# A written table of steps for every engine, in place of a greedy scheduler, in a two-layer audio tower on eight cores

**Profiler page.** One profiled execution on the slowest core, in us unless ns is written; L12 is line 12 of the kernel. 1 busy time (PEld: TensorE's weight loads), 2 busy tenths in 40 slices (PEclk: granted clock), 3 DMA queues, 4 the chain that ended last, 5 costly groups with the idle time before them and its releaser, 6 DMA issues. The chain is left out here.

```text
span 299.5 us, 6322 instructions; the slowest of 8 cores (289.4 to 299.5 us)
## 1 busy us (share of the span) xinstructions
PE 262.7 (88%) x2318; PEld 181.6 (61%) x2318; DVE 222.6 (74%) x655; ACT 194.6 (65%) x330; POOL 64.2 (21%) x129
## 2 busy tenths in 40 slices
...
GB/s 143 65 0 44 160 212 167 283 181 1 2 2 0 2 1 2 1 2 0 2 0 1 0 74 109 129 0 2 100 74 139 2 0 2 3 2 34 1 33 38
DMA packets 10627, 15.10 MB, mean 50 GB/s; under 512 B 1270, under 2 KB 8420, under 8 KB 10596
## 3 DMA queue, kind: packets, MB, share of 16 engines
...
## 5 line engine op out<-in xcount | busy, mean ns | idle before, releaser
L1230 ACT ACTIVATE probs<-st 125x500 f32<-125x500 f32 x168 | 91.3, 586 | 36.5 <-PE st L955 34.4
L1541 DVE CUSTOM_DVE_ANT_0 bank<-bank,causal 125x500 f32<-125x500 f32 (+1 forms) x128 | 77.0, 626 | 15.4 <-PE bank L935 14.6
L935 PE MATMUL bank<-kp,qp 96*125 96x250 bf16 (+1 forms) x384 | 70.0, 276 | 7.8 <-DMA kp<-spread 5.4
L955 PE MATMUL st<-qp,kp 108*125 108x250 bf16 (+1 forms) x384 | 61.4, 268 | 4.0 <-ACT probs L1230 2.3
L935 PEld LDWEIGHTS bank<-kp,qp 96*125 96x125 bf16 x384 | 45.0, 143 | 30.1 <-issue 11.8
L1399 POOL TENSOR_SCALAR_AFFINE_SELECT probs<-probs 125x500 f32<-125x500 f32 x48 | 30.8, 644 | 137.1 <-ACT probs L1230 137.0
L973 PE MATMUL acc<-probs,va 125*17 125x250 f32 (+1 forms) x768 | 53.1, 357 | 0.1
L955 PEld LDWEIGHTS st<-qp,kp 108*125 108x125 bf16 x384 | 40.1, 141 | 15.5 <-ACT probs L1230 11.7
L1186 ACT ACTIVATE qp<-bank 12x1000 bf16<-12x1000 bf16 (+1 forms) x32 | 31.4, 994 | 7.4 <-PE bank L1160 5.1
L1544 DVE TENSOR_REDUCE mx<-bank 125x1 f32<-125x250 f32 x64 | 26.5, 414 | 5.0 <-PE bank L935 4.9
L1186 ACT ACTIVATE xt<-bank 128x500 f32<-128x500 f32 (+4 forms) x24 | 12.8, 533 | 21.3 <-PE bank L853 11.4
...
## 6 DMA issues: line engine op xcount, KB each, us to landing
...
```

The costliest lines, as they stand in the source:

```text
L935: last = mm(o[0:TB, j * n + k:j * n + k + w], qp[0:KROWS, p, h0 + j, i % BP * TB:(i % BP + 1) * TB], kp[layer][0:KROWS, (k0 + k) // TP, h0 ...
L955: last = mm(st[n % SBANKS][0:TB, j * nq:(j + 1) * nq], kp[layer][:, kb // BP, h, kb % BP * TB:(kb % BP + 1) * TB], qp[:, p, h, TP - nq:TP] ...
L1230: nc.scalar.activation(probs[:, chunk % RING, half * 500:(half + 1) * 500], st[n % SBANKS][0:TB, 0:500], ACT.Exp, scale=scale).then_inc(s_ ...
L1541: ins = v.tensor_tensor_reduce(o[0:TB, 0:n], o[0:TB, 0:n], causal[:, SPLIT * TB - n:SPLIT * TB], 1.0, NEG, ALU.add, ALU.max, to)
```

**Starting point.**

| | before |
|---|---|
| runs, median of 3 | 299.07 us (296.61 to 313.21) |
| profiled execution | 301.24 us |
| its slowest core's span | 299.5 us (cores 289.4 to 299.5) |
| TensorE (PE) busy | 262.7 us (88%) |
| VectorE (DVE) busy | 222.6 us (74%) |
| ScalarE (ACT) busy | 194.6 us (65%) |
| GpSimd (POOL) busy | 64.2 us (21%) |

**Task.**

```python
def reference(x, ...):                      # x: 8 x 128 x 750, one batch element per core
    h = tok(x)                              # EWMA forwards and backwards over 750 tokens, then x @ W.T + b: 750 x 256
    h = h + attn0(layernorm(h))             # 16 heads of 16, causal softmax((q k) / sqrt(256)) v, then @ Wo
    h = h + experts(layernorm(h))           # top-1 of 8 experts: layernorm, W1 (256 x 64), gelu, W2 (64 x 256)
    h = h + attn1(layernorm(h))             # rotary q and k, causal softmax, @ Wo
    h = h + int8_ffn(layernorm(h))          # rows quantised to int8, product with quantised rhs 256 x 256
    return h
```

**Change tried.** The scheduler is gone. ORDER_TEXT holds each engine's steps as text, and step_named turns a word such as values:1:2:3:5 into the step. The steps, their needs and their instructions are the same, apart from waits: in some steps a wait is called ahead of another one, the wait for the causal mask's load is called once and not in every masked unit of the first layer, and value products of diagonal chunks in group 0 name the wait for their v.

```diff
-WORK = {
-    "scan": [("DVE", 4.0)], "prepare": [("POOL", 0.7)], "picks": [("POOL", 0.9)], "b2": [("DVE", 2.8)],
...
-FIRST = {("ao", 0): 391, ("ao", 0, 0): 8, ("ao", 0, 1): -51, ("ao", 0, 2): 58, ("ao", 1): 277, ("ao", 1, 0): -97,
...
-def program():
...
+def step_named(text):
+
+    name, *numbers = text.split(":")
+    return (name, *map(int, numbers))
...
+ORDER_TEXT = {
+    "PE": """
+tok:0 tok:1 tok:2 xt:0:0 qk0:0 qk0:1 xt:0:1 v:0:0 qk:0:0:1 qk:0:1:1 pack:0:0 pack:1:0 xt:0:2 pack:0:1 pack:1:1
...
+xt:2:1 scores:0:2:3:3:0 w1:0:0 scores:0:2:3:3:1 w1:0:1 values:0:2:3:0 values:0:2:3:1 mask:1 scores:0:2:3:4:0
+w2:0 w2:1 scores:0:2:3:4:1 w1:1:0 w1:1:1 scores:0:2:3:5:0 xt:3:0 scores:0:2:3:5:1 values:0:2:3:2 values:0:2:3:3
+qktok:0 qktok:1 w2:2 values:0:2:3:4 values:0:2:3:5 w2:3 turn:0:2:1 v:1:0 ao:0:2 wo:0:4 v:1:1 wo:0:5 xt:3:1
+pack1:0:0:0 v:1:2 pack1:1:0:0 qktok:2 pack1:0:0:1 pack1:1:0:1 qktok:3 pack1:0:1:0 xt:1:2 pack1:1:1:0 v:1:3
+logit:2 max:1:0:0 qk:1:0:1 max:1:0:1 mask:2 max:1:0:2 max:1:0:3 xt:2:2 qk:1:1:1 pack1:0:1:1 w1:2:0 max:1:0:4
+pack1:1:1:1 max:1:0:5 w1:2:1 max:1:1:0 max:1:1:1 shiftpe:1:0:0 w2:4 scores:1:0:0:0:0 max:1:1:2 w2:5
...
-ORDER = program()
+ORDER = {engine: [step_named(s) for s in text.split()] for engine, text in ORDER_TEXT.items()}
...
             def values(s, layer, p, g, k):
...
+                if k == 0:
+                    if a == 0:
+                        pe.wait_ge(s_zeroed, 1)
+
+                    need(pe, s_osb, a - ABANKS + 1)
                 if diagonal(p, k):
                     pe.wait_ge(s_masked, 2 * a + (kb - BP * p) + 1)
                 else:
                     pe.wait_ge(s_exp, SCORES[score_steps(layer, p, g, k)[-1]] + 1)
-                if k == 0:
-                    if a == 0:
-                        pe.wait_ge(s_zeroed, 1)
-
-                    need(pe, s_osb, a - ABANKS + 1)
+                if g == 0 and diagonal(p, k):
+                    await_done(pe, ("v", layer, kb))
...
             def scores(s, layer, p, g, k, half):
                 scale = (1.0 / 16.0, 0.25)[layer]
                 n, chunk = SCORES[s], CHUNKS[layer, p, g, k]
+                act.wait_ge(s_scores, n + 1)
                 if half == 0:
 
                     need(act, s_pv, chunk - RING + 1)
-                act.wait_ge(s_scores, n + 1)
...
-                    if layer == 0:
+                    if (layer, r, u) == FIRST_MASKED:
                         dve.wait_ge(s_load["causal"], 16)
                         dve.wait_ge(s_zeros, 1)
```

More of the change, by code:

```diff
@@ L80 @@
 SPLIT = 512 // TB
+FIRST_MASKED = next((0, r, u) for r in range(NR) for u, (i, _, together, k0, n) in enumerate(UNITS[r])
+                    if together == 1 and k0 + n == (i + 1) * TB)
 KEYS = [[BP * p] + list(range(1)) * (p > 0) + [BP * p + 1] + list(range(1, BP * p)) for p in range(NP)]
@@ L126, in strips_of @@
     return [i for i, q in enumerate((Q_PARTS, K_PARTS)[w]) if q in PIECES[p][piece]]
-def moved(s):
-    return SHIFT if s[0] == "shift" else BEGIN + MOVE[s[0]](*s[1:]) if s[0] in MOVE else 0.0
 def score_steps(layer, p, g, k):
     return [("scores", layer, p, g, k, half) for half in range(GH * queries_of(p, k) // 500)]
-def score_work(layer, p, g, k, half):
-    last = diagonal(p, k) and ("scores", layer, p, g, k, half) == score_steps(layer, p, g, k)[-1]
-    return [("PE", 0.22), ("ACT", 0.48)] + [("POOL", 0.65)] * last
@@ new lines @@
+qk:0:1:2 max:0:1:0 shiftpe:0:0:0 max:0:1:1 v:0:1 max:0:1:2 max:0:1:3 scores:0:0:0:0:0 scores:0:0:0:0:1 max:0:1:4
+max:0:1:5 scores:0:0:0:1:0 shiftpe:0:0:1 v:0:2 max:0:2:0 max:0:2:1 max:0:2:2 scores:0:0:1:0:0 scores:0:0:1:0:1
+shiftpe:0:1:0 values:0:0:0:0 max:0:2:3 max:0:2:4 max:0:2:5 max:0:2:6 scores:0:0:1:1:0 values:0:0:0:1 max:0:2:7
+max:0:2:8 scores:0:0:2:0:0 max:0:2:9 scores:0:0:2:0:1 max:0:2:10 v:0:3 max:0:2:11 max:0:2:12 values:0:0:1:0
+shiftpe:0:1:1 max:0:2:13 values:0:0:1:1 max:0:2:14 scores:0:0:2:1:0 max:0:2:15 max:0:3:0 v:0:4 scores:0:0:3:0:0
@@ new lines @@
+max:0:3:1 values:0:0:2:0 shiftpe:0:2:0 max:0:3:2 scores:0:0:3:0:1 max:0:3:3 v:0:5 max:0:3:4 scores:0:0:3:1:0
+scores:0:1:0:0:0 max:0:3:5 max:0:3:6 values:0:0:2:1 scores:0:1:0:0:1 max:0:3:7 max:0:3:8 scores:0:1:0:1:0
+shiftpe:0:2:1 values:0:0:3:0 max:0:3:9 scores:0:1:0:1:1 max:0:3:10 scores:0:1:0:2:0 values:0:0:3:1 max:0:3:11
+scores:0:1:0:3:0 max:0:3:12 scores:0:1:0:3:1 max:0:3:13 values:0:1:0:0 max:0:3:14 scores:0:1:1:0:0 max:0:3:15
+scores:0:1:1:0:1 values:0:1:0:1 scores:0:1:1:1:0 max:0:4:0 max:0:4:1 scores:0:1:1:1:1 turn:0:0:0 max:0:4:2
@@ new lines @@
+shiftpe:0:3:0 scores:0:1:1:2:0 scores:0:1:1:3:0 max:0:4:3 max:0:4:4 values:0:1:0:2 values:0:1:0:3 max:0:4:5
+scores:0:1:1:3:1 max:0:4:6 max:0:4:7 scores:0:1:2:0:0 turn:0:0:1 max:0:4:8 max:0:4:9 scores:0:1:2:0:1 max:0:4:10
+scores:0:1:2:1:0 max:0:4:11 bias1 values:0:1:1:0 values:0:1:1:1 max:0:4:12 shiftpe:0:3:1 max:0:4:13
+scores:0:1:2:1:1 values:0:1:1:2 values:0:1:1:3 scores:0:1:2:2:0 max:0:4:14 max:0:4:15 scores:0:1:2:3:0 ao:0:0
+max:0:5:0 scores:0:1:2:3:1 max:0:5:1 scores:0:1:3:0:0 values:0:1:2:0 scores:0:1:3:0:1 max:0:5:2 scores:0:1:3:1:0
@@ new lines @@
+max:0:5:3 values:0:1:2:1 max:0:5:4 scores:0:1:3:1:1 max:0:5:5 max:0:5:6 scores:0:1:3:2:0 turn:0:1:0 max:0:5:7
+shift:0:4 scores:0:1:3:3:0 max:0:5:8 values:0:1:2:2 values:0:1:2:3 max:0:5:9 max:0:5:10 scores:0:1:3:3:1
+max:0:5:11 scores:0:2:0:0:0 values:0:1:3:0 max:0:5:12 max:0:5:13 scores:0:2:0:0:1 max:0:5:14 max:0:5:15
+scores:0:2:0:1:0 values:0:1:3:1 scores:0:2:0:1:1 max:0:6:0 max:0:6:1 scores:0:2:0:2:0 values:0:1:3:2
+values:0:1:3:3 max:0:6:2 max:0:6:3 scores:0:2:0:3:0 scores:0:2:0:3:1 max:0:6:4 max:0:6:5 turn:0:1:1 max:0:6:6
@@ new lines @@
+scores:0:2:0:4:0 shift:0:5 wo:0:0 max:0:6:7 wo:0:1 scores:0:2:0:4:1 scores:0:2:0:5:0 max:0:6:8 values:0:2:0:0
+scores:0:2:0:5:1 max:0:6:9 scores:0:2:1:0:0 values:0:2:0:1 scores:0:2:1:0:1 scores:0:2:1:1:0 max:0:6:10
+max:0:6:11 values:0:2:0:2 values:0:2:0:3 max:0:6:12 max:0:6:13 values:0:2:0:4 values:0:2:0:5 scores:0:2:1:1:1
+scores:0:2:1:2:0 max:0:6:14 max:0:6:15 max:0:7:0 ao:0:1 scores:0:2:1:3:0 scores:0:2:1:3:1 max:0:7:1
+values:0:2:1:0 max:0:7:2 scores:0:2:1:4:0 values:0:2:1:1 values:0:2:1:2 max:0:7:3 shift:0:6 wo:0:2
@@ new lines @@
+scores:0:2:1:4:1 scores:0:2:1:5:0 max:0:7:4 max:0:7:5 max:0:7:6 wo:0:3 scores:0:2:1:5:1 max:0:7:7 values:0:2:1:3
+values:0:2:1:4 max:0:7:8 scores:0:2:2:0:0 scores:0:2:2:0:1 values:0:2:1:5 max:0:7:9 scores:0:2:2:1:0 max:0:7:10
+max:0:7:11 scores:0:2:2:1:1 xt:1:0 scores:0:2:2:2:0 scores:0:2:2:3:0 max:0:7:12 max:0:7:13 turn:0:2:0
+scores:0:2:2:3:1 scores:0:2:2:4:0 max:0:7:14 max:0:7:15 values:0:2:2:0 scores:0:2:2:4:1 xt:1:1 scores:0:2:2:5:0
+scores:0:2:2:5:1 shift:0:7 values:0:2:2:1 values:0:2:2:2 logit:0 scores:0:2:3:0:0 xt:2:0 scores:0:2:3:0:1
@@ new lines @@
+logit:2 max:1:0:0 qk:1:0:1 max:1:0:1 mask:2 max:1:0:2 max:1:0:3 xt:2:2 qk:1:1:1 pack1:0:1:1 w1:2:0 max:1:0:4
+pack1:1:1:1 max:1:0:5 w1:2:1 max:1:1:0 max:1:1:1 shiftpe:1:0:0 w2:4 scores:1:0:0:0:0 max:1:1:2 w2:5
+shiftpe:1:0:1 max:1:1:3 max:1:1:4 scores:1:0:0:0:1 max:1:1:5 rhsscale scores:1:0:0:1:0 scores:1:0:1:0:0
+max:1:2:0 max:1:2:1 max:1:2:2 values:1:0:0:0 max:1:2:3 xt:3:2 max:1:2:4 scores:1:0:1:0:1 max:1:2:5
+values:1:0:0:1 max:1:2:6 shiftpe:1:1:0 scores:1:0:1:1:0 max:1:2:7 max:1:2:8 values:1:0:1:0 max:1:2:9 max:1:2:10
@@ new lines @@
+max:1:2:11 qktok:4 scores:1:0:2:0:0 qktok:5 scores:1:0:2:0:1 shiftpe:1:1:1 max:1:2:12 scores:1:0:2:1:0 v:1:4
+values:1:0:1:1 max:1:2:13 qk:1:0:2 max:1:2:14 scores:1:0:3:0:0 qk:1:1:2 max:1:2:15 values:1:0:2:0
+scores:1:0:3:0:1 turn:1:0:0 scores:1:0:3:1:0 shiftpe:1:2:0 values:1:0:2:1 max:1:3:0 max:1:3:1 scores:1:1:0:0:0
+max:1:3:2 values:1:0:3:0 scores:1:1:0:0:1 max:1:3:3 scores:1:1:0:1:0 values:1:0:3:1 max:1:3:4 shiftpe:1:2:1
+scores:1:1:0:1:1 max:1:3:5 max:1:3:6 scores:1:1:0:2:0 values:1:1:0:0 scores:1:1:0:3:0 max:1:3:7 max:1:3:8
@@ new lines @@
+max:1:3:9 v:1:5 max:1:3:10 scores:1:1:0:3:1 max:1:3:11 scores:1:1:1:0:0 values:1:1:0:1 values:1:1:0:2 max:1:3:12
+scores:1:1:1:0:1 scores:1:1:1:1:0 max:1:3:13 max:1:3:14 values:1:1:0:3 max:1:3:15 scores:1:1:1:1:1
+scores:1:1:1:2:0 turn:1:0:1 scores:1:1:1:3:0 shiftpe:1:3:0 values:1:1:1:0 scores:1:1:1:3:1 values:1:1:1:1
+values:1:1:1:2 scores:1:1:2:0:0 max:1:4:0 max:1:4:1 max:1:4:2 values:1:1:1:3 max:1:4:3 scores:1:1:2:0:1
+max:1:4:4 scores:1:1:2:1:0 max:1:4:5 ao:1:0 max:1:4:6 scores:1:1:2:1:1 max:1:4:7 scores:1:1:2:2:0 rhsturn
@@ new lines @@
+max:1:4:8 max:1:4:9 scores:1:1:2:3:0 max:1:4:10 values:1:1:2:0 max:1:4:11 shiftpe:1:3:1 max:1:4:12
+values:1:1:2:1 max:1:4:13 scores:1:1:2:3:1 max:1:4:14 scores:1:1:3:0:0 max:1:4:15 wo:1:0 max:1:5:0
+scores:1:1:3:0:1 max:1:5:1 max:1:5:2 scores:1:1:3:1:0 values:1:1:2:2 values:1:1:2:3 scores:1:1:3:1:1 max:1:5:3
+max:1:5:4 shiftpe:1:4:0 wo:1:1 scores:1:1:3:2:0 max:1:5:5 max:1:5:6 scores:1:1:3:3:0 max:1:5:7 values:1:1:3:0
+max:1:5:8 max:1:5:9 scores:1:1:3:3:1 max:1:5:10 scores:1:2:0:0:0 max:1:5:11 values:1:1:3:1 scores:1:2:0:0:1
@@ new lines @@
```

(91 more changed lines are left out.)

221 lines of the change are left out of this document (36 added, 185 removed), and 5 rows, old and new, of the table FIRST.

**Effect.** Change in run time: -6.3%.

The changed kernel takes 279.96 us (median of 4 runs, 277.33 to 280.50) against 297.84 us for the kernel before in the same comparison: a ratio of 0.9366, 95% interval 0.9318 to 0.9415.

What follows compares the result with a forecast made beforehand. The prediction took TensorE to bound most of the span, with only idle time to win: half of two middle seams and a tenth of two busy stretches, some 6.3 us, so 299.1 - 6.3 = 292.8, near 293 us, range 286 to 300.

Steps and rivals of the forecast that it cites:

- TensorE bounds the kernel, and no order of steps makes its work there shorter: TensorE, busy 113.5 of 118 us (30 to 148) and 79.2 of 85 us (200 to 285): only idle time winnable.
- the clock at nothing: Clock at 0.83 between 180 and 200 us: a fuller stretch may give back a little, not counted.
- Half of the idle time in the two middle seams: At 148 to 165 and 180 to 200 us, attention steps fill half of 5.0 and 5.6 us idle time.
- Nothing from the start and the tail: First 30 us (6.0 us idle) stay; after 285 us (9.7 us idle) a dependent chain can't be filled: no gain.
- Nothing from the order of waits: Calling late waits first changes what an engine checks when, not what it waits for: no gain.
- The way to the other side, one more 3.4 us stall for the strips in each layer,: A misjudged transfer or bank ring stalls an in-order engine: plus 6.8, about 306 us; slower by over 2% had chance 0.12.

Runs made afterwards that it cites:

- wider middle: Changed kernel with the old list, but the table from first layer's round 5, second maximum, to second layer's fifth maximum: 286.99 us, ratio 0.9592 to the kernel before.
- its second half: Changed kernel with the old list, but the table for the middle's last 98 TensorE steps: 291.61 us, ratio 0.9771 to the kernel before.

**Why the prediction was right in its direction and a third of the size.**

**The main cause.** The forecast was 293 us, from 286 to 300; the kernel takes 279.96 us, ratio 0.9366. The largest single part of the gain is that the second half of the experts' work (the w2 products of three token blocks) and the first query-key products of the second layer run among the last group of the first layer's attention, and not behind it. The first w2 product starts at 122.5 us and not at 138.2 us on core 2, and with it all that leads to the second layer, so its first maximum starts at 157.1 and not at 172.4 us. With w2 of three blocks, one transpose and two query-key products put back behind the attention, as in the old list, and nothing else changed but what depends on them, the kernel took 291.80 us: 11.8 of the 18 us gone. The other way round, with the old list and the table for nothing but the stretch that holds this (98 of 627 TensorE steps), it took 291.61 us (ratio 0.9771), which is some 7 us of gain; with the table for a wider middle (189 steps) 286.99 us (ratio 0.9592), and with the table for all but that middle 293.20 us (ratio 0.9815).

By the medians of the cores the changed kernel ends 19.9 us sooner: 5.5 us are won by the last maximum of the first layer, 11.0 us from there to the first maximum of the second, where it takes 48.7 and not 59.7 us, and 3.4 us behind it. The 11.0 us aren't all waiting that is saved: on core 2 this stretch has 5.1 us less idle time and 5.8 us less busy time, since it holds 363 products in place of 402. The other 39 now stand ahead of it or behind it.

**"TensorE bounds the kernel, and no order of steps makes its work there shorter" failed.** This is the step that cost most. Nothing was taken for it, and busy TensorE time fell by 9.8 us on core 2, from 262.7 to 252.9, with the same 2318 products; on core 0 by 7.1 us, from 258.7 to 251.6. Two things were inside that "work":

- A value chunk (8 narrow f32 products) costs less behind another one. Timeline of TensorE, core 0, one chunk in the kernel before, then three in a row in the changed one:

```profile
113.07 0.62 PE L973 MATMUL acc<-probs,va 125*17 125x250 f32 x8
113.62 0.43 PE L853 MATMUL bank<-w_first,xn 125*128 125x125 f32 x2
```

```profile
113.20 1.46 PE L914 MATMUL acc<-probs,va 125*17 125x250 f32 x24
114.59 0.39 PE L894 MATMUL st<-qp,kp 108*125 108x125 bf16 x3
```

  From its start to the next product's start the single chunk takes 0.55 us, the three take 1.39 us, 0.46 us each. The two chunks that have another behind them save 0.13 us each (3 x 0.55 less 1.39 us, by two). The table has 29 value chunks right behind another, the old list 9. Over the whole of core 0 the 768 value products are busy 48.5 and not 52.4 us, 3.9 of the 7.1 us. With 18 of those places taken apart, the changed kernel took 283.77 us, 3.8 us more (ratio 0.9537 to the kernel before, against 0.9366), and on core 0, where the clock was full up to the tail in both, TensorE was busy 255.7 and not 251.6 us. Those 18 places at 0.13 us make an estimate of 2.3 us; where the remainder comes from wasn't traced. The Trainium skill, page "TensorEngine Tiling (Array Packing)", section "Key Properties", says that changing the tiling mode drains TensorE. The kernel writes the value products of four heads 32 partitions apart, with 17 weight columns each, and the score and maximum products around them have 125, so such a change would stand at both ends of a run of value chunks; the 0.13 us fit that, but the trace doesn't show the mode, so this reason stays argued.

- Part of the busy time was at half the clock. Core 2 of the kernel before, the stretch of the wait for strips and what came behind it, clock in the third column from the end:

```profile
190.50:193.10 2.60, 0.62 (x9) 0.13 (x8) 0.00 (x0) 2.57 (x4) 0.29 (x1) 1.00 0.64 140
193.10:199.90 6.80, 5.42 (x39) 3.78 (x40) 3.59 (x13) 2.53 (x5) 1.27 (x2) 0.50 0.00 1
```

  TensorE stands nearly still, and then runs 6.8 us at 1.2 and not 2.4 GHz. Ahead of the tail core 2 had 13.6 us at that level before and 3.4 us after. The forecast had put the clock at nothing. Cores that run the same list differ by it, and by the waits ahead of it: before, core 0 with 3.4 us at half speed has a span of 290.5 us, core 2 with 13.6 us one of 299.5. TensorE's maximum products on core 2, then on core 0, with their idle time:

```profile
L935 PE MATMUL bank<-kp,qp 96*125 96x250 bf16 (+1 forms) x384 | 70.0, 276 | 7.8 <-DMA kp<-spread 5.4
L935 PE MATMUL bank<-kp,qp 96*125 96x250 bf16 (+1 forms) x384 | 68.0, 268 | 2.5 <-ACT qp L1186 1.9 <-DVE mx L1544 0.2
```

  Of the 9.0 us between these two cores 4.0 are busy time, which goes with the slower clock, and 5.0 idle time, about the 5.4 us wait for the strips of keys, which core 0's row doesn't have. After, core 0 with no half speed has 273.7 us and core 2 with 3.4 us has 277.9: 1.3 us busy, 2.9 us idle. The slowest core gained 21.6 us in the profiled executions and core 0 16.8; of the 4.8 us between them, 2.7 go with the clock and the other 2.1 with idle time.

The Trainium skill, page "Perfetto Trace Analysis", section "Identifying the Most-Contended Engine", calls the busy share of matmuls a poor measure of how close TensorE is to its roofline. The traces agree in this: the same 768 value products are 52.4 us of busy time in one order and 48.5 us in the other, so a stretch that is busy for 113.5 of 118 us can still hold time to give.

**Half of the idle time in the two middle seams: right that idle time could be won there, wrong in how and how much.** The prediction let scores, maxima and value products fill the seams and took 2.5 and 2.8 us there, 6.3 in all. It treated a seam as a hole of fixed length, made by norms, experts and projections of the last part. It is a dependent line, that of the first two parts: in both lists the w2 products of the last part's two blocks stand behind the first maximum of the second layer. The table starts this line sooner by running its steps inside the attention. On core 2 TensorE's idle time from the last maximum of the first layer to the first of the second fell from 6.7 to 1.6 us, and in the whole span by 11.8 us and not 6.3. From that first maximum to the last value product it fell from 10.8 to 4.6 us. In the kernel with the experts put back the stretch between the two maxima has 9.8 us of idle time: its length follows when the line begins.

**Nothing from the start and the tail: nearly right.** TensorE's idle time in the first 30 us went from 6.0 to 4.8 us. The tail behind the last value product even grew, from 16.0 to 18.2 us. The two misses are small and point opposite ways.

**Nothing from the order of waits: nearly right.** With the old list and the new waits alone the kernel took 295.97 us, ratio 0.9947 (0.9907 to 0.9988), so they are worth 0.1% to 0.9% there, some 1.6 us. With the table and the old waits it took 279.45 us, no slower than with the new ones (279.96).

**The way to the other side, one more 3.4 us stall for the strips in each layer,** did not come: the longest such wait of TensorE's products is now 1.7 us.

What stays open is the third of the gain that the rest of the table brings. It is not one step: with the table for all but the middle, the last maximum of the first layer comes 4.6 us sooner (108.1 against 112.7, median of the cores), 1.6 us of that are lost by the first maximum of the second layer, and 1.9 us more are won behind it. Open too is how much of the wider middle's gain over its second half (286.99 against 291.61 us) is the attention steps themselves, and how much is what the later joint cost. Pairing value chunks by hand in the old list, without moving what depends on them, made it slower (300.62 us, against 295.97 us for the old list with the same waits), so that property alone is not the explanation either.
